# A feed-forward and an ALiBi attention put into one program, with ALiBi's bias added on TensorE

**Trace summary.** The page is one execution under the profiler, slowest core; times in us unless marked ns, Lnnn a source line. Parts: engine busy times, 40 slices in busy tenths (PEclk is TensorE's granted clock), DMA queues, the critical chain, the costliest instruction groups (busy, mean ns, idle before and its releaser), DMA issues. The chain is left out here.

```text
span 1946.7 us, 43266 instructions
## 1 busy us (share of the span) xinstructions
PE 1694.7 (87%) x15744; PEld 1000.1 (51%) x15744; DVE 1514.0 (78%) x2893; ACT 1031.5 (53%) x2056; POOL 716.1 (37%) x941
## 2 busy tenths in 40 slices
PE   5999999589999999979946775777777889999998
PEld 2656665357777677845533442222222346656565
DVE  5766666689989898859876989999999478666654
ACT  2666666245555555534415764888888533323222
POOL 4644321487767766503352343454441000000000
PEclk9999999889999999989977997999999999999999
DMA  9601000100000000000002111333331013212121
GB/s 241 176 24 53 26 13 2 56 20 12 12 10 11 10 8 4 2 1 1 1 9 49 41 36 37 88 96 92 95 85 40 23 62 100 84 59 81 63 82 49
DMA packets 87661, 94.90 MB, mean 49 GB/s; under 512 B 17568, under 2 KB 63264, under 8 KB 87456
## 3 DMA queue, kind: packets, MB, share of 16 engines
q1 hardware_dynamic: 83712, 87.76, 15.8%
q10 hardware_dynamic: 2976, 2.32, 0.5%
q0 software_dynamic: 768, 2.10, 0.4%
HBM read 78.51 MB, written 10.22 MB: 46 GB/s over the span
## 5 line engine op out<-in xcount | busy, mean ns | idle before, releaser
L257 PE MATMUL ps<-arena 128*128 128x512 f16 (+6 forms) x6464 | 1094.6, 325 | 57.4 <-DVE arena L1900 13.9
L257 PEld LDWEIGHTS ps<-arena 128*128 128x128 f16 (+1 forms) x6464 | 604.9, 100 | 446.9 <-issue 43.4
L1533 ACT ACTIVATE arena<-ps 128x512 f32<-128x512 f32 x512 | 278.6, 598 | 72.3 <-PE ps L1465 49.6
L1547 DVE TENSOR_REDUCE arena<-ps 128x4 f32<-128x1024 f32 x256 | 305.3, 1218 | 11.1 <-PE ps L1457 11.0
L1513 PE MATMUL ps<-arena 128*32 128x256 f32 x2048 | 164.2, 393 | 2.8 <-ACT arena L1542 0.6
L1457 PE MATMUL ps<-arena 31*128 31x256 f16 x1024 | 102.6, 276 | 73.2 <-ACT arena L1533 52.2
L2356 DVE TENSOR_TENSOR arena<-ps,arena 128x512 f32<-128x512 f32 x96 | 66.1, 689 | 128.2 <-ACT arena L2248 111.3
L2248 ACT ACTIVATE arena<-ps 128x512 f32<-128x512 f32 x96 | 57.1, 596 | 178.8 <-PE ps L257 178.6
L1457 PEld LDWEIGHTS ps<-arena 31*128 31x128 f16 x1024 | 34.8, 92 | 188.3 <-DVE arena L1547 153.2
L1020 POOL TENSOR_TENSOR arena<-arena 128x512 f32<-128x512 f32 x96 | 98.8, 1043 | 44.7 <-DVE arena L203 43.7
L623 POOL TENSOR_TENSOR arena<-arena 128x256 f32<-128x256 f32 x64 | 39.3, 614 | 188.6 <-DVE arena L593 188.6
(11 more groups left out here) (199 smaller groups left out, 2919.7 us busy)
## 6 DMA issues: line engine op xcount, KB each, us to landing
arena<-moe_cw SPq DMA_DIRECT2D x64, 192.0 KB, 2.7
arena<-moe_cw SPq DMA_DIRECT2D x64, 128.0 KB, 2.9
arena<-in_L_ffn_gate_up_proj SPq DMA_DIRECT2D x16, 384.0 KB, 3.4
ch_out<-arena SPq DMA_DIRECT2D x32, 128.0 KB
arena<-moe_cw SPq DMA_DIRECT2D x64, 64.0 KB, 2.7
ch_keys<-arena SPq DMA_DIRECT2D x48, 64.0 KB, 2.0
arena<-ch_keys SPq DMA_DIRECT2D x64, 48.0 KB
arena<-arena SPq DMA_DIRECT2D x192, 16.0 KB
```

Of the source, the lines that this page charges most:

```text
L257: last = nc.tensor.matmul(out, a, b, start=start and n == 0, stop=stop and n == len(pairs) - 1, skip_group_check=not group)
L1533: nc.scalar.activation(pT[:, b % 3, g], ps[:, T[n % len(T)], :].rearrange("p (u t) -> p u t", u=KD), ACT.Exp, scale=CH_SCALE).then_inc(s_e ...
L1547: nc.vector.tensor_reduce(m[:, half % 2, 2 * half_pair:2 * half_pair + 2, j, :], ps[:, bank(user):bank(user) + 2, :].rearrange("p g (u s) ...
```

**Old kernel.**

- median of 3 runs: 1947.57 us (1943.87 to 1948.71)
- the profiled execution: 1948.45 us, span 1946.7 us
- TensorE busy: 1694.7 us (87%)
- VectorE busy: 1514.0 us (78%)
- ScalarE busy: 1031.5 us (53%)
- GpSimd busy: 716.1 us (37%)

**Computes.**

```python
def _sparsify_2to4(h):
    g = h.reshape(B, S, I // 4, 4)
    a = jnp.abs(g)
    _, idx = jax.lax.top_k(a, 2)
    pos = jnp.arange(4)
    mask = (pos == idx[..., 0:1]) | (pos == idx[..., 1:2])
    return (g * mask.astype(g.dtype)).reshape(B, S, I)
# _L0_ffn_ref
h = jax.nn.silu(jnp.einsum('bsh,hi->bsi', x, w_gate)) * jnp.einsum('bsh,hi->bsi', x, w_up)
h_sparse = _sparsify_2to4(h)
return jnp.einsum('bsi,ih->bsh', h_sparse, w_down)
# _L1_attn_ref: 16 heads of 16, 4 key and value heads
att = jnp.einsum('bhqd,bhkd->bhqk', q, k) * scale
rel = pos[None, :] - pos[:, None]
alibi = slopes[:, None, None] * rel[None, :, :].astype(jnp.float32)
...
att = att + alibi[None]
att = att + causal[None, None]
att = jax.nn.softmax(att.astype(jnp.float32), axis=-1).astype(q.dtype)
y = jnp.einsum('bhqk,bhkd->bhqd', att, v)
return y @ Wo
# the whole
x = x + _L0_attn_ref(_layernorm(x, axis=-1), ...)
x = x + _L0_xattn_ref(_layernorm(x, axis=-1), ctx_2048, ...)
x = x + _L0_ffn_ref(_layernorm(x, axis=-1), L0_ffn_w_gate, L0_ffn_w_up, L0_ffn_w_down)
x = x + _L1_attn_ref(_layernorm(x, axis=-1), L1_attn_Wq, L1_attn_Wk, L1_attn_Wv, L1_attn_Wo)
x = x + _L1_xattn_ref(_layernorm(x, axis=-1), ctx_2048)
x = x + _L1_ffn_ref(_layernorm(x, axis=-1), ...)
```

**Change tried.** The feed-forward stage joins the barrier-free program. ALiBi's bodies can now be run in part: its setup and the first four of its steps stand among the feed-forward's last units (37 to 40), and the rest starts at step 4. ALiBi's buffers move to memory that the feed-forward doesn't use; its keys and values share one accumulation bank, its scores get two. `settle` for ALiBi is split into 12 tiles, in the feed-forward's unit 37, and 4 tiles at its end. The arrays are cleared in pieces during ALiBi's steps. The bias, split into three bf16 parts that add up to it, is multiplied by an identity matrix and accumulated with the scores on TensorE, and the factor 0.25 goes into the query copy; VectorE's pass that scaled the scores and added the bias is gone. The exponential is written over the shifted logits. The channel attention's wait for ALiBi's end moves to its first transposed scores. In the diff the bodies that were only moved or indented are left out.

```diff
+AT_ALIBI = (159 * KB, 197 * KB)
...
+FFN_ALIBI = (37, 38, 39, 40)
...
+def ffn_stage(core, w, alibi):
...
+    ahead = alibi.ahead
...
+    def gpsimd(pool):
+        ahead.open_gpsimd(pool)
...
+    def vector(dve):
+        ahead.open_vector(dve)
+        settle(core, dve, "ffn", 1)
...
+        norm(0, range(SUBS))
+        for e in range(1, FFN_UNITS + FFN_LAG + 4):
...
+            if e == FFN_ALIBI[0]:
+                settle(core, dve, "al_first", 2, range(TILES - SUBS))
+            if e in FFN_ALIBI:
+                ahead.vector(dve, 0, ahead.begun, FFN_ALIBI.index(e), FFN_ALIBI.index(e) + 1)
+        settle(core, dve, "al_last", 2, range(TILES - SUBS, TILES))
...
+    def tensor(pe):
+        ahead.open_tensor(pe)
...
+            if e in FFN_ALIBI:
+                ahead.tensor(pe, 0, ahead.begun, FFN_ALIBI.index(e), FFN_ALIBI.index(e) + 1)
+            d = e - FFN_LAG
+            if d >= 0:
+                j, u = d // FFN_FFT, d % FFN_FFT
...
+                for s in range(SUBS):
+                    last = product(nc, ps[:, ACC[s // 2], s % 2 * D:(s % 2 + 1) * D], [q[:, d % FFN_MEMBERS, s * P:(s + 1) * P] for q in hT],
+                                   [q[:, u, :] for q in w.down], u == 0 and s % 2 == 0, u == FFN_FFT - 1, group=False)
+                last.then_inc(s_down, 1)
...
+    def scalar(act):
+        ahead.open_scalar(act)
...
+            if e in FFN_ALIBI:
+                ahead.scalar(act, 0, ahead.begun, FFN_ALIBI.index(e), FFN_ALIBI.index(e) + 1)
...
+    return Programs(lambda sp: None, tensor, scalar, vector, gpsimd, (s_added, TILES))
...
+            if b == 0 and b_pair == 0:
+                pe.wait_ge(*keys.accumulated)
...
-    def clear(pool):
-        nc.gpsimd.memset(qp.bitcast(F32), 0.0).then_inc(s_zero, 1)
-        nc.gpsimd.memset(vz, 0.0).then_inc(s_ones, 1)
-        pool.wait_ge(s_ones, 1)
-        for j in range(CH_HALF):
-            last = nc.gpsimd.memset(vz[:, :, :, :, j, 16 + j], 1.0)
-        last.then_inc(s_ones, 1)
+    def clear(pool, part):
+
+        if part < CH_RING * 2:
+            r, half = part // 2, part % 2
+            nc.gpsimd.memset(qp[:, r, half * CH_HALF:(half + 1) * CH_HALF].bitcast(F32), 0.0).then_inc(s_zero, 1)
+        elif part < CH_RING * 2 + 4:
+            f, u = (part - CH_RING * 2) // 2, part % 2
+            nc.gpsimd.memset(vz[:, f, u], 0.0).then_inc(s_ones, 1)
+        else:
+            pool.wait_ge(s_ones, 4)
+            for j in range(CH_HALF):
+                last = nc.gpsimd.memset(vz[:, :, :, :, j, 16 + j], 1.0)
+            last.then_inc(s_ones, 1)
...
+ALIBI_PARTS = 3
+ALIBI_AHEAD = 4
+ALIBI_CLEARED = 13
...
-    LNB, QB, KB_, VB, SC, PT, O, ACC = range(8)
+    LNB, QB, KVB, PT, O, ACC = 0, 1, 2, 7, 4, 5
+    SC = (3, 6)
...
-    logits, e, prob = (sb(c, [P, 2, 8, S], F32) for c in ("logits", "e", "prob"))
+    logits, prob = (sb(c, [P, 2, 8, S], F32) for c in ("logits", "prob"))
+    e = logits
...
+            k, s, a = unit(t, L_SCORE)
+            if alive(k):
+                pe.wait_ge(k_kept.sem, k_kept.at(i, s + 1))
+                pe.wait_ge(q_kept.sem, q_kept.at(i, s + 1))
+                pe.wait_ge(s_bias, 2 * ALIBI_PARTS)
+                pe.wait_ge(shifted.sem, shifted.at(i, k - 1))
+                for n in range(ALIBI_PARTS):
+                    nc.tensor.matmul(ps[:, SC[k % 2], :].rearrange("p (r n) -> p r n", r=2), ident[:, :], parts[:, n, :].unsqueeze(1).broadcast_to([P, 2, ALIBI_KVH * S]),
+                                     start=n == 0, stop=False, skip_group_check=True)
+                for b in range(2):
+                    last = nc.tensor.matmul(ps[b * S:(b + 1) * S, SC[k % 2], :], qT[:, s % 2, a, b * S:(b + 1) * S],
+                                            kT[:, s % 2, b].rearrange("p h k -> p (h k)"), start=False, stop=True, skip_group_check=True)
+                last.then_inc(scored.sem, 1)
...
+                if isinstance(i, int) and i == 0 and k == 0:
+                    pe.wait_ge(*ffn().ahead)
...
+        steps(pe, lambda i, alive, **part: tensor_body(pe, i, alive, **part), start=ALIBI_AHEAD)
...
-        settle(core, dve, "al", 2)
-        credit(dve, normed, x_lo, biased, maxed, shifted, totalled, inverse, o_lo, added)
-        nc.vector.memset(v, 0.0).then_inc(s_zero, 1)
-        dve.wait_ge(s_zero, 1)
-        dve.wait_ge(s_const, 16)
-        dve.sem_inc(s_zero, 1)
...
-                    lg = logits[:, k % 2]
-                    dve.wait_ge(scored.sem, scored.at(i, k + 1))
-                    dve.wait_ge(exped.sem, exped.at(i, k - 1))
-                    nc.vector.scalar_tensor_tensor(out=lg.rearrange("p (r g) k -> p r (g k)", r=2), in0=ps[:, SC, :].rearrange("p (r n) -> p r n", r=2),
-                                                   scalar=ALIBI_SCALE, in1=bias.rearrange("p g k -> p (g k)").unsqueeze(1).broadcast_to([P, 2, ALIBI_KVH * S]),
-                                                   op0=ALU.mult, op1=ALU.add).then_inc(biased.sem, 1)
-                    dve.wait_ge(biased.sem, biased.at(i, k + 1))
-                    nc.vector.tensor_reduce(top[:, k % 2, :], lg, AX.X, ALU.max).then_inc(maxed.sem, 1)
-                    dve.wait_ge(maxed.sem, maxed.at(i, k + 1))
-                    nc.vector.tensor_tensor(lg, lg, spread(top[:, k % 2, :], S), ALU.subtract).then_inc(shifted.sem, 1)
-                k, s, a = unit(t, L_TURN)
...
+                sc = ps[:, SC[k % 2], :].rearrange("p (h k) -> p h k", k=S)
+                dve.wait_ge(scored.sem, scored.at(i, k + 1))
+                nc.vector.tensor_reduce(top[:, k % 2, :], sc, AX.X, ALU.max).then_inc(maxed.sem, 1)
+                dve.wait_ge(maxed.sem, maxed.at(i, k + 1))
+                dve.wait_ge(probs.sem, probs.at(i, k - 1))
+                nc.vector.tensor_tensor(logits[:, k % 2], sc, spread(top[:, k % 2, :], S), ALU.subtract).then_inc(shifted.sem, 1)
...
+    def open_gpsimd(pool):
+        credit(pool, probs)
+        nc.gpsimd.memset(v, 0.0).then_inc(s_zero, 1)
+        pool.wait_ge(s_const, 16)
+        nc.gpsimd.tensor_copy(ident, core.ident).then_inc(s_bias, 1)
+        left = bias.rearrange("p g k -> p (g k)")
+        for n in range(ALIBI_PARTS):
+            nc.gpsimd.tensor_copy(parts[:, n, :], left).then_inc(s_bias, 1)
+            pool.wait_ge(s_bias, 2 * n + 2)
+            if n < ALIBI_PARTS - 1:
+                nc.gpsimd.tensor_tensor(left, left, parts[:, n, :], ALU.subtract).then_inc(s_bias, 1)
...
-        nc.gpsimd.memset(keys.rows, 1.0).then_inc(s_ones, 1)
-        ahead.clear(pool)
...
+                if i == 0:
+                    nc.gpsimd.memset(keys.rows[:, t // 2, t % 2 * CH_HALF:(t % 2 + 1) * CH_HALF], 1.0).then_inc(s_ones, 1)
+                if 1 <= i < STEPS - 1 and (i - 1) * ALIBI_UNITS + t < ALIBI_CLEARED:
+                    ahead.clear(pool, (i - 1) * ALIBI_UNITS + t)
...
-            ffn_stage(core, ffn)
-        with core.stage():
...
-            last.append(alibi_stage(core, alibi, keys, last[1]))
+            last.append(alibi_stage(core, alibi, keys, last[1], lambda: last[3]))
+            last.append(ffn_stage(core, ffn, last[2]))
             together(core, *reversed(last))
```

More of the change, by code:

```diff
@@ L232, in spread, with steps @@
     return ap.unsqueeze(len(ap.shape)).broadcast_to([*ap.shape, n])
-def steps(engine, body, unrolled=0):
-    body(0, lambda k: k >= 0)
+def steps(engine, body, unrolled=0, start=0):
+    body(0, lambda k: k >= 0, **({"start": start} if start else {}))
     with engine.Fori(1, STEPS - unrolled) as i:
@@ L1104, in ffn_stage @@
     BEATS, VOTES = 4, 7
[L1106 to L1110, removed]
-                if k >= FFN_MEMBERS:
[L1112 to L1230, removed]
-                    if u == 0:
-                        pe.wait_ge(s_added, SUBS * j)
-                    for s in range(SUBS):
-                        last = product(nc, ps[:, ACC[s // 2], s % 2 * D:(s % 2 + 1) * D], [q[:, d % FFN_MEMBERS, s * P:(s + 1) * P] for q in hT],
-                                       [q[:, u, :] for q in w.down], u == 0 and s % 2 == 0, u == FFN_FFT - 1, group=False)
-                    last.then_inc(s_down, 1)
-        @block.scalar
-        def _(act):
-            def x_hi(j, c):
-                act.wait_ge(s_turned, KD * j + c + 1)
-                if j >= 2:
-                    act.wait_ge(s_up, FFN_FFT * (j - 1))
-                nc.scalar.activation(xT[0][:, j % 2, c], ps[:, R, :], ACT.Copy).then_inc(s_xhi, 1)
-            for c in range(KD):
-                x_hi(0, c)
-            for e in range(FFN_UNITS + FFN_LAG):
-                if 1 <= e <= FFN_UNITS:
-                    k = e - 1
-                    g = k // FFN_MEMBERS
-                    act.wait_ge(s_h, k + 1)
-                    if g >= 2:
-                        act.wait_ge(s_beats, BEATS * (g - 1))
-                    nc.scalar.activation(mag[:, g % 2, k % FFN_MEMBERS], h[:, g % 2, k % FFN_MEMBERS], ACT.Abs).then_inc(s_mag, 1)
-                k = e - FFN_LAG + 1
```

(207 more changed lines are left out.)

283 lines of the change are left out of this document (126 added, 157 removed).

**After the run.** Change in run time: -1.5%.

The changed kernel takes 1916.47 us (median of 4 runs, 1915.14 to 1919.81) against 1947.56 us before (median of 4 runs, one more than above): the ratio is 0.9845, with a 95% interval of 0.9832 to 0.9857, or 31 us less.

A forecast was written before the change was run, and what follows sets the result against it. The prediction took the kernel, where changed, as bound by the hand-over from the feed-forward to ALiBi, then by VectorE. 20 + 12 - 1 = 31 us gained gave 1916 us, range 1901 to 1929 us.

The forecast's parts named there:

- 20 us from the hand-over: Feed-forward to ALiBi: clears leave the gap, statistics and first projections run earlier; about 20 us gained, all on the path.
- 12 us from ALiBi's steps: Steady ALiBi: VectorE's bias pass of 21.9 us goes; 12 us of it counted, since TensorE becomes the next limit.
- 1 us for the clears in pieces: ALiBi's steps: clears in pieces on GpSimd may stretch a few VectorE operations, 0 to 4 us back, 1 us counted.
- the first score: Hand-over: first ALiBi score read around 1016 to 1018 us instead of 1037.91 us, about 20 us gained.
- The clears held VectorE: Hand-over: small statistics steps last as long as GpSimd's clears, one 5.79 us inside a 6.92 us memset.
- the nine steps up to 1023.4 us: Statistics at the hand-over before the change: nine steps taken as undisturbed, under 3 us together, the basis for the settle estimate.
- the four-tile settle: Hand-over: only four tiles' statistics remain after the last additions, an estimated 4 us.
- The early ALiBi steps cost the feed-forward some 6 us and save more: Feed-forward's end: early ALiBi work in TensorE's order holds up the last down products by some 6 us, within a net gain.
- The statistics of 12 tiles in VectorE's idle time: Feed-forward's end: statistics of 12 tiles are computed while VectorE waits for the last down products; part of the 20 us.
- TensorE becomes the next limit: Steady ALiBi: 96 bias products, an estimated 29 us, about fill TensorE's idle time over some 115 us.
- The gain is kept behind ALiBi: Channel attention behind ALiBi: bound by VectorE, so it should simply start earlier and keep the gain.

**Why the prediction was right.**

The forecast was 1916 us, in a range of 1901 to 1929, as a sum of 20 us from the hand-over and 12 us from ALiBi's steps, less 1 us for the clears in pieces. The kernel took 1916.47 us. The parts measured 18.8 us and 13.8 us; by the forecast's own sign, the first score, the hand-over gave only 15.8 us, chiefly since the feed-forward starts 2.3 us later. The mechanism of the second part was incomplete, and part of the agreement of the total is luck: 3.3 us that the trace gains behind ALiBi, which nothing explains, make up for most of what the hand-over lacked.

**The main cause.** The 31 us come from ALiBi's steps and from the hand-over from the feed-forward to them. The largest single piece is a pair: in ALiBi's steps, taking the bias pass off VectorE and giving the scores a second bank (of the accumulation memory that TensorE writes) work only together. From the first to the last maximum of the scores:

| | one score bank | two score banks |
|---|---|---|
| bias pass on VectorE | 132.2 and 132.9 us | 134.6 us |
| bias products on TensorE | 132.0 us | 119.1 us |

The left upper corner is the kernel before, without and with its clears moved, where keys and values still have a bank each; the right upper one has exponentials in memory of their own, as before the change. The kernel with the changed code but one bank took 1931.01 us, with two banks 1916.47: the pair is worth 13 to 15 us. At the hand-over, the clears are the largest piece: with nothing but them moved, the kernel of before took 1937.47 us, 9.8 us less. ALiBi's early steps add 4.1 us (1920.6 us without them). These pieces make 27 to 29 us if they may be added; the rest would be the split statistics and the removed barrier, less a later start of the feed-forward.

**The clears held VectorE: right.** The prediction read from the timeline that small statistics steps lasted as long as GpSimd's memsets, one of them 5.79 us inside a memset of 6.92 us. With the clears in pieces the same step took 0.71 us, and the twelve steps 3.4 us instead of 14.0. The Trainium skill, "SBUF — State Buffer", section "SBUF: two separate sides", says that VectorE and GpSimd share a port pair that an instruction holds to its end while the other is blocked, for some VectorE forms only. The traces agree: the sixteen aggregations of statistics ran in 1.17 us beside the same memset that then stretched the step behind them to 5.79 us.

```profile
1008.24 1.17 DVE L218 BATCH_NORM_AGGREGATE arena<-arena 128x2 f32<-128x6 f32 x16 [0.98 <-PEq L112]
```

Pieces don't bound the wait by their own length, though. In the changed kernel a step lasted 1.28 us across a GpSimd subtraction and a piece of 0.95 us behind it, and without the early ALiBi steps one lasted 2.85 us across a subtraction and two pieces. The forecast also called the nine steps up to 1023.4 us undisturbed, but two of them took 0.53 us beside GpSimd's subtractions, against 0.17 us alone; its estimate of 4 us for the four-tile settle still held (3.9 us, 2.8 us without the early steps).

**The early ALiBi steps cost the feed-forward some 6 us and save more: right, the cost was larger.** The feed-forward's last additions came 8.3 us later in relation to its first ones. Without the early steps the kernel took 1920.6 us, 4.1 us more than with them: they take 11.6 us out of the gap and put 7.5 us on the feed-forward's tail.

**The statistics of 12 tiles in VectorE's idle time: right.** Without the early steps, last addition to first maximum still took 17.6 us, against 23.7 us in the kernel of before with its clears moved. Of the 6.1 us, 4.6 lie in front of ALiBi's first normalisation: by the two timelines 1.9 us are shorter statistics and 2.7 us the idle time and ALiBi's setup around them. No run tries them apart. The 12 tiles fit into the wait: without the early steps VectorE's idle time before the last additions was 0.42 us, against 7.85 in the kernel before, and the feed-forward's additions took 90.9 us from first to last, against 90.1.

**The step that failed: where the 12 us of ALiBi come from.** The prediction took the removed pass, 21.9 us of VectorE, as the gain, and discounted it because TensorE would become the limit. It didn't name the second score bank. The pass alone brought less than 1 us (132.0 against 132.9 us). With the pass on VectorE, a bank was free again as soon as the pass had read it, after 0.7 us; without it the bank is held through the maximum and the subtraction, twice 0.7 us, and the next unit's bias and score products on TensorE (0.65 to 0.82 and 1.03 us) can't start meanwhile. With one bank VectorE was therefore busy only 31.07 of 40 us, and the steps took as long as ever. The second bank opens that ring, but only inside a tile: from the maximum of a tile's first unit to that of its second it took 3.20 us before, 3.35 with the products and one bank, 2.82 with both changes. From there to the next tile it takes 4.86 us with one bank or two (4.94 before), since bias products stand there in place of the pass, in one chain with the query copy and the projections. The Trainium skill, "Perfetto Trace Analysis", section "Matmuls", advises to rotate independent products through different banks so that the reading of one overlaps the next. The runs agree for products that carry the bias, 119.1 against 132.0 us, and show that the rule gives nothing while the reading engine is itself full: 134.6 us with two banks and the pass on VectorE, where it was busy 36.07 of 40 us.

**Not foreseen: TensorE's clock has a share in ALiBi's gain.** Where the granted clock was full in both traces, the changed kernel's stretch is shorter by 8.6 us than in the kernel before, by 8.3 than with one bank, by 8.5 than with two banks and the pass on VectorE. The other 5.1, 4.6 and 7.0 us lie in the three to six intervals between two maxima in which the clock fell for a while to the lower of its levels, 1.2 instead of 2.4 GHz: in the kernel before four such intervals took 5.97 to 6.62 us, the like at full clock 4.94. Over the stretch the clock was 0.94 before, 0.99 after, with TensorE busy 97.10 of 132.90 and 111.01 of 119.10 us. The last fall before came at 1127.5 us, behind 10 us in which TensorE worked 5.80; the changed kernel has one fall. No run holds the clock fixed, so how much of this share belongs to the change stays open. The hand-over runs in part at the lower level too, in both kernels: before, TensorE did nothing for 21.11 us, and ALiBi's first 24 projection products then took 2.42 us at a clock of 0.50, where later ones take 1.35 us at 1.00; after, the clock was 0.51 to 0.52 in two stretches of some 3 us (from 1004 and from 1013.6 us) and 1.00 between them.

**TensorE becomes the next limit: right, but it isn't alone.** After the change it is busy 38.66 of 40 us. The 96 bias products took 26.0 us (29 forecast). Yet the kernel without them (and so without bias and mask) was only 3.1 us shorter from first to last maximum, and took 1915.18 us in all: TensorE then waited 13.9 us in 95 for ScalarE's copies of the transposed probabilities. Taking 26.0 us of work off the fullest engine gained 3.1.

**The clears in pieces stretch VectorE's work in ALiBi's steps, 1 us: not seen there.** With only the clears moved, the steps took 132.2 us against 132.9.

**Not foreseen: the feed-forward starts later.** From the cross attention's last maximum to the feed-forward's first transposes, 1.9 us were lost, since the setup of ALiBi now stands there: VectorE sits idle 1.70 us in front of its first statistics step instead of 0.96, and GpSimd's splitting of the bias into three parts stretches steps beside it, from 0.17 to 0.53 us. In the two runs without that splitting (bias on VectorE) the loss was 0.8 and 0.9 us.

**The gain is kept behind ALiBi: right.** The channel attention's first maximum came 30.0 us earlier. The rest of the 33.3 us between the two spans lies behind it and is not explained by any run; the medians differ by 31.1 us.

**What to carry to other kernels.**

Before work is moved from a full engine to another, follow the buffer as well as the engine: the moved pass may have been what set the buffer free early, and then the move pays only with a second buffer. Look at a large memset on GpSimd as a stop for VectorE's small steps, and cut it into pieces; keep them apart where such steps run, since one step waited through several GpSimd instructions in a row (2.85 us). When a change fills an idle engine, read the granted clock of both traces before all of the gain is put down to the change's own mechanism. Work slipped in among a stage's last steps delays that stage through in-order engines, so count both sides: here 11.6 us saved against 7.5 us lost.

**What the runs showed of the hardware that was not expected.**

- A VectorE step on 16 elements per partition took 0.17 us by itself, 0.71 us with a 0.92 us piece of a memset running, and 5.79 us inside a memset of 6.92 us, while aggregations of statistics beside that same memset took their usual 1.17 us for sixteen. Three steps with two inputs took 0.17 to 0.18 us each beside a piece of a memset, but up to 0.53 us beside a GpSimd subtraction.
- Writing the exponentials over the logits cost nothing that shows in the changed kernel (0.7 us of waiting for GpSimd in front of the subtraction), but 13 us (1945.06 against 1931.85 us) once a pass that writes the logits stood first in the unit.
